# Causal attention between two half feed-forwards: the small-part score products of two heads on separate halves of the array's rows

## The edit

The low parts of k of the two heads share one tile, head 0 in rows 0 to 63 and head 1 in rows 64 to 127; for head 1 the two parts of q change places, so that its high part lies in rows 64 to 127 as well. The zeros and their memsets go. The second product contracts 64 rows, and the heads alternate, each on its own half of the rows and into its own PSUM tile. Scores are made in three steps for a group (largest block, second block, the two small blocks), each with both heads; the two small blocks lie side by side in a PSUM tile. The lists of TensorE, ScalarE and VectorE for a pair are ordered anew.

```diff
     for part in range(2):
-        to = slice(HEAD_DIM * part, HEAD_DIM * (part + 1))
-        queue.dma_start(o.q_hl[u][h][to, cols].bitcast(F32), rows_of(o, h, part, cols)).then_inc(o.filled_qk[u][c], 16)
-        queue.dma_start(o.k_hh[u][h][to, cols].bitcast(F32), rows_of(o, 2 + h, 0, cols)).then_inc(o.filled_qk[u][c], 16)
+        q_to, k_to = (slice(HEAD_DIM * n, HEAD_DIM * (n + 1)) for n in (part ^ h, part))
+        queue.dma_start(o.q_hl[u][h][q_to, cols].bitcast(F32), rows_of(o, h, part, cols)).then_inc(o.filled_qk[u][c], 16)
+        queue.dma_start(o.k_hh[u][h][k_to, cols].bitcast(F32), rows_of(o, 2 + h, 0, cols)).then_inc(o.filled_qk[u][c], 16)
...
-    queue.dma_start(o.k_low[u][h][0:HEAD_DIM, :].bitcast(F32), rows_of(o, 2 + h, 1, slice(0, SEQ))).then_inc(o.filled_low[u], 16)
+    to = slice(HEAD_DIM * h, HEAD_DIM * (h + 1))
+    queue.dma_start(o.k_low[u][to, :].bitcast(F32), rows_of(o, 2 + h, 1, slice(0, SEQ))).then_inc(o.filled_low[u], 16)
...
-        UNITS = [(h, r) for h in range(2) for r in (3, 2, 1, 0)]
+        UNITS = [(h, r) for r in (3, 2, 1, 0) for h in range(2)]
+        STEPS = [(3,), (2,), (1, 0)]
...
-            x0 = P if block == 4 else 0
+            x0 = CHUNK if r == 0 else P if block == 4 else 0
...
-            def score(p, i, u, g, k):
-                h, r = UNITS[k]
-                if k == 0 and g == 0:
+            def score(p, i, u, g, s):
+                if s == 0 and g == 0:
...
-                if some(unit(p, g, k) - 2):
-                    pe.wait_ge(scores_taken, unit(p, g, k) - 2)
-                q = q_hl[u][h][:, P * TILES[g][r]:P * (TILES[g][r] + 1)]
-                x0, x1 = scores_at(g, k)
-                for a, b in ((x0, min(x1, CHUNK)), (CHUNK, x1)):
-                    if b > a:
-                        out, keys = wide_banks[k % 2][:, a:b], slice(a - x0, b - x0)
-                        nc.tensor.matmul(out, q, k_hh[u][h][:, keys], start=True, stop=False)
-                        last = nc.tensor.matmul(out, q, k_low[u][h][:, keys], start=False, stop=True)
-                last.then_inc(scores_full, 1)
+
+                def parts(r):
+                    x0, x1 = scores_at(g, 6 - 2 * r)
+                    return [(a, b, slice(a - x0, b - x0)) for a, b in ((x0, min(x1, CHUNK)), (max(x0, CHUNK), x1)) if b > a]
+
+                def queries(r):
+                    return slice(P * TILES[g][r], P * (TILES[g][r] + 1))
+
+                for h in range(2):
+                    if some(unit(p, g, 2 * s) - 2 + h):
+                        pe.wait_ge(scores_taken, unit(p, g, 2 * s) - 2 + h)
+                    for r in STEPS[s]:
+                        for a, b, keys in parts(r):
+                            nc.tensor.matmul(wide_banks[h][:, a:b], q_hl[u][h][:, queries(r)], k_hh[u][h][:, keys],
+                                             start=True, stop=False)
+                for r in STEPS[s]:
+                    pieces = parts(r)
+                    for a, b, keys in pieces:
+                        for h in range(2):
+                            rows = slice(HEAD_DIM * h, HEAD_DIM * (h + 1))
+                            last = nc.tensor.matmul(wide_banks[h][:, a:b], q_hl[u][h][rows, queries(r)], k_low[u][rows, keys],
+                                                    start=False, stop=True)
+                            if (a, b, keys) == pieces[-1]:
+                                last.then_inc(scores_full, 1)
...
                 if t < 2:
-                    pe.wait_ge(probs_done, unit(p, g, 4 * t + 3))
+                    pe.wait_ge(probs_done, unit(p, g, 6 + t))
```

TensorE's list for one pair `p`, old and new (the lists of the other two engines follow it):

```diff
-score(p,1,0) turn(0,0) turn(0,1) score(p,1,1) turn(0,2) ahead(0) times_v(p-1,1,2) turn(0,3) turn(0,4) score(p,1,2)
-turn(0,5) turn_sums(0) score(p,1,3) ahead(1) score(p,1,4) times_v(0,0) turn(0,6) score(p,1,5) project_out(p-1,1)
-turn(0,7) ahead(2) score(p,1,6) times_v(0,1) turn(0,8) turn(0,9) ahead(3) score(p,1,7) times_v(0,2) turn(1,0)
-next_score(0) turn(1,1) next_score(1) ahead(4) turn(1,2) turn(1,3) times_v(0,3) next_score(2) ahead(5) next_score(3)
-turn(1,4) turn(1,5) next_score(4) ahead_v(0) turn(1,6) next_score(5) turn(1,7) turn_sums(1) times_v(1,0) turn(1,8)
-ahead_v(1) project_out(p,0) turn(1,9) ahead_v(2) next_score(6) next_score(7) times_v(1,1) ahead_v(3)
+turn(0,0) score(p,1,0) turn(0,1) turn(0,2) ahead(0) turn(0,3) turn(0,4) times_v(p-1,1,2) turn(0,5) turn_sums(0)
+score(p,1,1) times_v(0,0) turn(0,6) ahead(1) project_out(p-1,1) turn(0,7) ahead(2) score(p,1,2) times_v(0,1) turn(0,8)
+ahead(3) turn(0,9) times_v(0,2) turn(1,0) turn(1,1) next_score(0) times_v(0,3) turn(1,2) turn(1,3) ahead(4)
+next_score(1) turn(1,4) ahead(5) turn(1,5) times_v(1,0) turn(1,6) turn_sums(1) ahead_v(0) turn(1,7) turn(1,8)
+ahead_v(1) next_score(2) project_out(p,0) ahead_v(2) turn(1,9) times_v(1,1) ahead_v(3)
```

More of the change, by code:

```diff
@@ L36 @@
 Operands = namedtuple("Operands", "parts terms cross rotated k_hh q_hl k_low proj_full proj_free sum_done high_done low_done "
-                                  "zeros_done filled_qk filled_low cos sin tables_arrived")
+                                  "filled_qk filled_low cos sin tables_arrived")
 Early = namedtuple("Early", "mean_full centred_done square_done var_full ln_done rstd_done xn_done high_done low_done "
@@ L547, in _ @@
                     pool.wait_ge(low_done, 2)
-                    for h in range(2):
-                        nc.gpsimd.memset(o.k_low[0][h][HEAD_DIM:P, :].bitcast(F32), 0.0).then_inc(o.zeros_done, 1)
-                    pool.wait_ge(o.zeros_done, 2)
                     pool.wait_ge(ahead.w_arrived, 16 * (PAIRS // 2))
@@ L628, in attention @@
         o.q_hl.append([sb(f"q_hl1{h}", [P, SEQ], F32R) for h in range(2)])
-        o.k_low.append([sb(f"k_low1{h}", [P, SEQ], F32R) for h in range(2)])
+        o.k_low.append(sb("k_low1", [P, SEQ], F32R))
         k_hh, q_hl, k_low = o.k_hh, o.q_hl, o.k_low
         proj_full, proj_free, sum_done, high_done, low_done = o.proj_full, o.proj_free, o.sum_done, o.high_done, o.low_done
-        filled_qk, filled_low, zeros_done = o.filled_qk, o.filled_low, o.zeros_done
+        filled_qk, filled_low = o.filled_qk, o.filled_low
         TILES = [(0, 1, 6, 7), (2, 3, 4, 5)]
@@ L642, in attention @@
                  [(j, (h,)) for j in range(4) for h in range(2)] + [(4, (0, 1)), (5, (0, 1))]]
-        RING = [[0, 1, 2, 3, 4, 5, 7, 9, 10, 11], [12, 13, 14, 15, 16, 17, 18, 19, 21, 23]]
-        RING_SUM, RING_OUT = [6, 20], [22, 8]
+        RING = [[0, 1, 2, 3, 4, 5, 7, 9, 10, 11], [12, 13, 14, 15, 16, 17, 18, 20, 21, 23]]
+        RING_SUM, RING_OUT = [6, 19], [22, 8]
         NR = 24
@@ L693, in scores_at @@
         def scores_at(g, k):
-            block = TILES[g][UNITS[k][1]]
-            x0 = P if block == 4 else 0
+            r = UNITS[k][1]
+            block = TILES[g][r]
+            x0 = CHUNK if r == 0 else P if block == 4 else 0
             return x0, x0 + P * (block + 1)
@@ L798, in next_score @@
                         score(p + 1, i + u, 1 - u, 0, k)
[L799 to L808, removed]
+                    elif k == 0:
+                        early_mean(nc, early, 0, x, proj_bank)
+                    elif k == 1:
+                        pe.wait_ge(early.centred_done, 1)
+                        early_mean(nc, early, 1, x, proj_bank)
+                        pe.wait_ge(early.centred_done, 2)
+                        early_variance(nc, pe, early, 0, proj_bank)
+                    else:
+                        pe.wait_ge(early.ln_done, 1)
+                        early_variance(nc, pe, early, 1, proj_bank)
+                turn(p, 0, 0)
                 score(p, i, u, 1, 0)
-                turn(p, 0, 0)
                 turn(p, 0, 1)
-                score(p, i, u, 1, 1)
                 turn(p, 0, 2)
                 ahead(0)
+                turn(p, 0, 3)
+                turn(p, 0, 4)
                 if has_prev:
                     times_v(p - 1, i - 1 + u, 1 - u, 1, 2)
-                turn(p, 0, 3)
-                turn(p, 0, 4)
-                score(p, i, u, 1, 2)
                 turn(p, 0, 5)
                 turn_sums(p, 0)
-                score(p, i, u, 1, 3)
-                ahead(1)
-                score(p, i, u, 1, 4)
+                score(p, i, u, 1, 1)
                 times_v(p, i, u, 0, 0)
                 turn(p, 0, 6, 1 if has_prev else 2)
-                score(p, i, u, 1, 5)
+                ahead(1)
                 if has_prev:
@@ L832, in pair @@
                 ahead(2)
-                score(p, i, u, 1, 6)
+                score(p, i, u, 1, 2)
                 times_v(p, i, u, 0, 1)
                 turn(p, 0, 8)
+                ahead(3)
                 turn(p, 0, 9)
-                ahead(3)
-                score(p, i, u, 1, 7)
                 times_v(p, i, u, 0, 2)
                 turn(p, 1, 0)
+                turn(p, 1, 1)
                 next_score(0)
-                turn(p, 1, 1)
-                next_score(1)
-                ahead(4)
```

(83 more changed lines are left out.)

## The computation

```
x = x + 0.5 * ffn(layernorm(x))        # silu(x Wg) * (x Wu), then Wd; hidden 384
x = x + attention(layernorm(x))        # 16 heads of 64, rotary, causal softmax
x = x + 0.5 * ffn(layernorm(x))
# x: 4 x 1024 x 128, float32
scores = einsum('bhid,bhjd->bhij', q, k) * 64 ** -0.5
probs  = softmax(where(causal, scores, -inf))
out    = einsum('bhij,bhjd->bhid', probs, v)
```

## Baseline

| what | value |
|---|---|
| time, median of 3 | 1251.76 us (1251.71 to 1252.58) |
| the profiled execution | 1256.88 us, span 1255.0 us |
| TensorE busy | 1220.6 us, 97% |
| ScalarE busy | 892.1 us, 71% |
| VectorE busy | 734.1 us, 58% |
| first score products, L732 | 288.8 us, 768 matmuls |
| second score products, L733 | 255.7 us, 768 matmuls |
| granted TensorE clock, mean | 0.99 |

### Its profile

How to read it: one execution, slowest core, us unless ns; L and a number is a source line. 1 busy time by engine, 2 the same in 40 slices (tenths; PEclk the granted TensorE clock), 3 DMA queues, 4 the chain that set the end, 5 groups by cost and what they waited for, 6 DMA issues and landing times. The chain is left out here.

```text
span 1255.0 us, 26509 instructions
## 1 busy us (share of the span) xinstructions
PE 1220.6 (97%) x7264; PEld 845.1 (67%) x7264; DVE 734.1 (58%) x1790; ACT 892.1 (71%) x1945; POOL 401.6 (32%) x223
## 2 busy tenths in 40 slices
PE   7996999999999999999999999999999999999898
PEld 4554776767676767676767777676767676766465
DVE  5565656565656565656566666556555656564454
ACT  4764777777777777777777777677777777777574
POOL 3343423332323333333333332323332333330000
PEclk8997999999999999999999999999999999999999
DMA  6236556565554555555555555546555455543000
GB/s 253 85 120 161 135 127 164 129 170 128 153 143 128 138 144 142 133 142 141 138 139 140 153 128 141 156 119 170 128 157 140 131 138 146 135 101 78 11 35 33
DMA packets 118606, 164.84 MB, mean 131 GB/s; under 512 B 14384, under 2 KB 64432, under 8 KB 118448
## 3 DMA queue, kind: packets, MB, share of 16 engines
q1 hardware_dynamic: 118176, 163.70, 49.2%
q10 hardware_dynamic: 400, 0.79, 0.3%
HBM read 53.02 MB, written 10.75 MB: 51 GB/s over the span
## 5 line engine op out<-in xcount | busy, mean ns | idle before, releaser
L1017 DVE CUSTOM_DVE_ANT_0 probs<-wide,tri_mask 128x1024 f32<-128x1024 f32 (+7 forms) x512 | 382.4, 754 | 251.0 <-PE wide L733 247.5
L922 ACT ACTIVATE shared_a<-bank 128x512 f32<-128x512 f32 (+2 forms) x640 | 338.5, 550 | 165.5 <-PE bank L749 159.6
L911 ACT ACTIVATE probs<-probs,neg_max 128x1024 f32<-128x1024 f32 (+7 forms) x512 | 394.5, 772 | 84.3 <-DVE neg_max L1017 82.1
L749 PEld LDWEIGHTS bank<-ident,probs 128*128 128x128 f32 x2304 | 259.5, 140 | 132.2 <-issue 70.1
L153 POOL TENSOR_TENSOR rotated<-terms,cross 128x1024 f32<-128x1024 f32 x62 | 148.5, 2396 | 613.0 <-DVE cross L147 612.8
L749 PE MATMUL bank<-ident,probs 128*128 128x128 f32 x2304 | 343.5, 278 | 1.1 <-ACT shared_a L922 0.4
L766 PE MATMUL bank<-shared_a,v_cur 128*64 128x256 f32 (+3 forms) x1792 | 297.3, 453 | 0.0
L732 PE MATMUL wide<-k_hh,q_hl 128*128 128x512 f32 (+3 forms) x768 | 288.8, 378 | 7.7 <-DMA k_low<-parts 5.5
L733 PE MATMUL wide<-k_low,q_hl 128*128 128x512 f32 (+3 forms) x768 | 255.7, 345 | 0.0
L766 PEld LDWEIGHTS bank<-shared_a,v_cur 128*64 128x64 f32 x1792 | 108.8, 136 | 121.8 <-issue 85.2
L732 PEld LDWEIGHTS wide<-k_hh,q_hl 128*128 128x128 f32 x768 | 146.3, 191 | 36.3 <-issue 24.1
(11 more groups left out here) (143 smaller groups left out, 1235.6 us busy)
## 6 DMA issues: line engine op xcount, KB each, us to landing
q_hl<-parts SPq DMA_DIRECT2D x254, 128.0 KB, 2.7
k_hh<-parts SPq DMA_DIRECT2D x254, 128.0 KB, 2.7
v_cur<-shared_b SPq DMA_DIRECT2D x32, 512.0 KB, 4.3
inv_sum<-inv_scratch SPq DMA_DIRECT2D x128, 128.0 KB, 3.1
k_low<-parts SPq DMA_DIRECT2D x63, 256.0 KB, 4.2
xn_cur<-xn_scratch SPq DMA_DIRECT2D x15, 1024.0 KB, 6.6
w_qk<-w_scratch SPq DMA_DIRECT2D x32, 256.0 KB, 3.1
w_scratch<-first_w_parts SPq DMA_DIRECT2D x8, 512.0 KB, 3.1
```

The lines of the kernel that those rows point to most:

```text
L749: last = nc.tensor.transpose(ring[at % 2][:, col:col + P], probs[g][:, h, OFFSET[g][r] + j * P:OFFSET[g][r] + (j + 1) * P], ident[:])
L911: nc.scalar.activation(own, own, ACT.Exp, bias=neg_max[g][:, col], scale=-1.0, accum_out=sums[g][:, col]).then_inc(probs_done, 1)
L922: nc.scalar.activation(turned[:, slot, to], ring[at % 2][:, 0:w * len(heads)], ACT.Copy).then_inc(ring_free[at % 2], signals)
L1017: nc.vector.tensor_tensor_reduce(out=part_of_probs(g, k), in0=wide_banks[k % 2][:, x0:x1], in1=tri_mask[:, SEQ - (x1 - x0):], scale=1.0, s ...
```

## Measured

Run time went up by 2.2%.

The changed kernel takes 1280.87 us (1276.06 to 1284.38, four runs) against 1252.17 us (1251.71 to 1253.64): a ratio of 1.0225, 95% interval 1.0187 to 1.0262. It is 28.7 us slower, where 38 us less was forecast. The profiled execution spans 1281.5 us.

The account below looks back on a forecast made before the run. The prediction took TensorE, 97% busy, to bound the attention. Per pair 1.7 + 0.6 - 1.2 - 0.2 = 0.9 us, some 29 us over 32 pairs, raised to 38 us, gave 1214 us, range 1183 to 1246.

Parts of the forecast that it names:

- TensorE bounds the attention: In the attention, TensorE is busy 97% of the span, so time taken out of its list shortens the kernel.
- Row halves: 1.7 us a pair of heads from overlap: Second score products of two heads overlap on their row halves: 2.0 us a pair at most, 1.7 us counted on.
- 1.2 us back for twelve changes of kind: Entering and leaving the row halves six times a pair costs twelve new changes of about 0.1 us, 1.2 us.
- Six changes of kind saved by scores in steps: Six score steps a pair in place of sixteen units save some six changes in TensorE's list, 0.6 us.
- The sum of 29 us raised to 38 us: Over 32 pairs the gain of some 29 us was raised to 38 us, as changes may partly hide behind weight loads.
- Waits of 0.2 us a pair: TensorE's new list waits for exponentials before turns and for maximum 6 at a pair's end: 0.2 us a pair allowed.
- The strongest way to the other side: Slower case: row halves hardly overlap and turns wait about 0.8 us a pair for last exponentials, about 1277 us; chance 0.11.

## Review

### Why the prediction was wrong

Main cause: the new order of the lists makes TensorE wait for the engines behind it. With most of ScalarE's and VectorE's score work left out (maxima and exponentials over 128 keys alone, copies of turned probabilities of 128 columns alone), and the fills merged, that is, q and k of the next pair brought by 8 transfers in place of 16, the new lists take 1233.4 us and the old ones 1243.0 us; with that work they take 1267.7 and 1248.7 us. The waits cost the new lists 34.3 us and the old ones 5.7 us, and that turns 9.6 us of gain into 19 us of loss. The fill, which the new lists await for longer, adds some 10 us (13.2 against 3.5 in the table). The medians, from one kernel to the next; they come from several batches, in which the kernel before took 1251.4 to 1253.1 us, so a step is good to 1 or 2 us:

| step | us | change |
|---|---|---|
| kernel before | 1252.2 | |
| q and k filled in 8 transfers, not 16 | 1248.7 | -3.5 |
| most of ScalarE's and VectorE's score work left out | 1243.0 | -5.7 |
| new lists, with turn(1,6) moved ahead of times_v(1,0), second products on whole rows | 1252.4 | +9.4 |
| second products on row halves | 1233.4 | -19.0 |
| the work of ScalarE and VectorE back | 1267.7 | +34.3 |
| 16 transfers again, turn(1,6) back in its place: the changed kernel | 1280.9 | +13.2 |

- **TensorE bounds the attention, so time out of its list shortens the kernel, "as long as the others keep up".** The first half held; the condition did not, and it was judged by busy shares (ScalarE 71%, VectorE 58%). ScalarE was 69% busy after the change and idle for 0.81 us just before TensorE waited for it. A share says whether an engine has room over the whole span. It does not say whether a result is there in the 0.1 us between two entries of a list.
- **Row halves: 1.7 us a pair of heads from overlap, 1.2 us back for twelve changes of kind (the later start of a product that follows one of another kind), so 0.5 us or 16 us in all.** The net was right, 19.0 us with that work left out, 0.6 us a pair, but both terms were too large and their errors cancelled, which is luck. By the starts in the traces of the new lists without that work, on whole rows and on halves, the second products of a pair save 1.5 us by overlap, and entering and leaving the halves costs 0.9 us: 0.09 us at each of six entries and 0.09 to 0.15 us at three of the exits, those into a turn or an output projection. In the step with two pieces of 512 keys for each head the four second products went from 1.01 to 0.67 us. The Trainium skill, "TensorEngine Tiling (Array Packing)", Tiling Modes, says that a change of tiling mode drains TensorE; the 0.09 us at the entry agree. In the real kernel little of the gain arrived: with the new lists and whole rows it took 1284.8 us, with the halves 1280.9 us. What TensorE saved it then waited.
- **Six changes of kind saved by scores in steps, 0.6 us a pair or 19 us.** This step failed: nothing was saved. With the work of the other engines left out, the new lists on whole rows were 9.4 us slower than the old ones (1252.4 against 1243.0). Two waits that were left, for the fill and for a PSUM bank, come to some 10 us in that run's trace, so TensorE's own lists are about equally long. The trace shows why there is no gain: products with v that followed scores now follow turns. The step into them is 0.20 us from a turn, where a step between turns is 0.11, much as it was 0.33 us from a second product of 512 columns, where the next score came after 0.23.
- **The sum of 29 us raised to 38 us, because the changes might hide behind weight loads.** No row stood behind these 9 us. The changes into and out of the halves did cost less than priced, 0.9 us a pair against 1.2, but no run says that weight loads hid them.
- **Waits of 0.2 us a pair, 6 us.** This was the large miss: 34.3 us, 1.1 us a pair, and the fill besides. Late exponentials were named, and one late maximum at the end of a pair, and together they were given 0.2 us. Ahead of turn(0,0), the first turn of a pair, the trace after shows no wait; the waits stand elsewhere: turn(1,1) for the last exponential, 0.3 us in every pair; head 1's second score step (next_score(1)) for its maximum, 0.3 us in every pair; turn(1,7) for a ring bank (one of the two PSUM banks that the turned blocks share) that turn(1,6) had just filled, some 0.6 us in every second pair; and the next pair's scores for the fill, 1.1 us in every second pair against 0.54 us before. By the trace the first three come to some 0.3 us a pair each; the runs show their sum alone.
- **The strongest way to the other side, "the row halves hardly overlap and the turns wait", 1277 us.** The time was close, partly by luck. It laid 0.8 us a pair on the last exponentials, which cost 0.3 us; the rest of the waits had other causes, and the halves overlapped all the same.

Moving single entries did not help. With the next pair's third score step put between turn_sums and turn(1,7) the changed kernel took 1291.8 us, because project_out then waited for the bank. With merged fills and turn(1,6) earlier it took 1267.7 us against 1265.9 us with merged fills alone, because the turns beside it waited. There are two ring banks here, and mostly one engine that empties them, so an entry that comes sooner takes the wait along. Only merging the fills took a wait away for good: 1280.9 to 1265.9 us. The Trainium skill, "TensorEngine Tiling (Array Packing)", Performance Considerations, says that tiling speeds up TensorE but not the emptying of PSUM, which may then be the bottleneck. Here the 19.0 us of the row halves shrank to 3.9 us in the real kernel, which agrees in part: ScalarE was idle for 0.81 us just before one of the waits, so what was short there was response, not throughput.

### What to carry to other kernels

When TensorE's list in a tuned kernel is reordered, price every entry by its distance from what it consumes (last maximum, last exponential, ring bank, transfer), in microseconds of list between them, not by the busy shares of the engines that deliver. To learn whether a slower list is longer or only waits, leave out the work of the engines behind it in both versions: here the sign turned. Before moving an entry away from a wait on a shared bank, look at who uses the bank next.

### What had not been expected of the hardware

- Two matmuls on the two row halves overlap, but not fully. Four of 512 columns took 0.67 us and 1.01 us on whole rows, up to the start of what follows, 1.5 times as fast where 2 times would be the full overlap. By single starts the two halves begin within 0.01 us of each other, and the next two follow after 0.33 us, where two on whole rows take 0.46 us. On the column halves, from which the prediction took its overlap, two products with v of 512 columns take 0.42 us, as long as one output projection of 512 columns on the whole array (0.43 us): there the overlap is full.
- The granted clock fell in two short spells of the changed kernel's attention, in two windows of 50 us whose mean is 0.97:

```profile
250.00:300.00 50.00, 47.77 (x300) 30.51 (x297) 27.62 (x74) 34.25 (x81) 17.34 (x9) 0.97 0.45 121
300.00:350.00 50.00, 48.62 (x316) 30.95 (x314) 30.64 (x79) 36.39 (x86) 14.02 (x8) 1.00 0.61 160
...
750.00:800.00 50.00, 48.12 (x305) 31.12 (x303) 29.07 (x73) 34.84 (x80) 16.13 (x9) 0.97 0.45 113
```

  The third figure from the end is the clock; the mean of 0.97 comes from about 3 us at the lower level, 1.2 GHz. Both spells follow a wait of 1.4 us or more for the fill in which TensorE stood idle; three other such waits are followed by none. next_score(0), otherwise 1.78 us, took 3.0 and 2.9 us there, so the two spells cost about 2.3 us beyond the waits themselves.
